# A two-layer decoder on one core: self attention masked on VectorE with row sums from ScalarE, earlier loads at five stage heads, and another order in the quantised layer

**Trace summary.** How to read it: one execution, slowest core, us unless ns; L and a number is a source line. 1 busy time by engine, 2 the same in 40 slices (tenths; PEclk the granted TensorE clock), 3 DMA queues, 4 the chain that set the end, 5 groups by cost and what they waited for, 6 DMA issues and landing times. The chain is left out here.

```text
span 3601.3 us, 106433 instructions
## 1 busy us (share of the span) xinstructions
PE 3094.3 (86%) x43162; PEld 2078.6 (58%) x43162; DVE 1996.9 (55%) x4770; ACT 1554.2 (43%) x3954; POOL 288.3 (8%) x992
## 2 busy tenths in 40 slices
PE   7877975567999999995988999999999999996898
PEld 4434542336766777662546667767776767673444
DVE  3776767774555555552215555555555555555454
ACT  2434544552222222222016666666666666663433
POOL 1001000000000000001000000000000000002222
PEclk9988997778999999997999999999999999998899
DMA  3002002001000000001013333333333333330100
GB/s 111 8 6 49 10 17 83 0 0 50 1 0 0 0 0 0 0 1 59 18 35 86 91 90 90 91 90 89 93 89 91 88 90 91 92 91 13 73 38 35
DMA packets 287909, 176.16 MB, mean 49 GB/s; under 512 B 23526, under 2 KB 277046, under 8 KB 287852
## 3 DMA queue, kind: packets, MB, share of 16 engines
q1 hardware_dynamic: 285100, 172.21, 16.2%
q0 software_dynamic: 2752, 3.18, 0.5%
HBM read 164.36 MB, written 14.16 MB: 50 GB/s over the span
## 5 line engine op out<-in xcount | busy, mean ns | idle before, releaser
L1954 PE MATMUL ps<-de_hg,st_at 128*32 128x128 f32 x16384 | 515.2, 274 | 0.3 <-DVE st_at L2116 0.3
L1954 PEld LDWEIGHTS ps<-de_hg,st_at 128*32 128x32 f32 x16384 | 423.8, 110 | 31.4 <-DVE st_at L2116 0.5
L2019 ACT ACTIVATE st_th<-ps,st_sw 128x128 f32<-128x128 f32 x1024 | 292.7, 368 | 239.0 <-PE ps L1926 239.0
L2099 DVE TENSOR_TENSOR st_th<-ps,st_sw 128x512 f32<-128x512 f32 x256 | 177.1, 692 | 158.4 <-PE ps L1926 158.4
L1366 PEld LDWEIGHTS ps<-sa_xt,w_wq 128*128 128x128 f32 x2048 | 234.1, 193 | 11.0 <-issue 9.2
L1366 PE MATMUL ps<-sa_xt,w_wq 128*128 128x128 f32 x2048 | 237.3, 277 | 1.9 <-ACT sa_xt L1482 1.9
L1437 PE MATMUL ps<-sa_wo,sa_ct 128*128 128x512 f32 x512 | 226.4, 601 | 13.1 <-issue 13.1
L1915 PE MATMUL ps<-st_hk,st_cwt 112*32 112x128 f32 x4096 | 164.7, 278 | 80.8 <-DMA st_hk<-padded_alignments 77.0
L1926 PE MATMUL ps<-st_fs,st_waf 32*128 32x128 f32 x4096 | 186.5, 296 | 13.4
L2377 PE MATMUL ps<-rf_wb,rf_sp 128*128 128x512 bf16 x768 | 177.0, 383 | 14.0 <-DVEq L2508 14.0
L1915 PEld LDWEIGHTS ps<-st_hk,st_cwt 112*32 112x32 f32 x4096 | 100.3, 109 | 145.7 <-ACT st_gt L2038 101.3
(11 more groups left out here) (402 smaller groups left out, 5696.1 us busy)
## 6 DMA issues: line engine op xcount, KB each, us to landing
st_hk<-padded_alignments SPq DMA_DIRECT2D x254, 448.0 KB, 3.6
X<-in_x_dram SPq DMA_DIRECT2D x16, 512.0 KB, 9.3
out_dram<-X SPq DMA_DIRECT2D x16, 512.0 KB, 2.7
w_wq<-in_Wq_perm_dram SPq DMA_DIRECT2D x1, 4096.0 KB
sa_wo<-in_Wo_perm_dram SPq DMA_DIRECT2D x1, 4096.0 KB, 13.0
gate_inputs<-dp_ro SPq DMA_DIRECT2D x16, 256.0 KB, 2.3
st_rin<-gate_inputs SPq DMA_DIRECT2D x128, 32.0 KB, 3.2
rf_wf<-in_weightT_dram SPq DMA_DIRECT2D x8, 512.0 KB, 8.2
```

Of the source, the lines that this page charges most:

```text
L1954: ins = pe.matmul(R[g][32 * q:32 * q + 32, :], at[g][:, b, :], hg[:, BG * g + b, q * P:(q + 1) * P], start=False, stop=(b == BG - 1), tile ...
L2019: ins = act.activation(th[g][:, b, :], sums(g, 0)[:, b // 2, (b % 2) * P:(b % 2 + 1) * P], ACT.Tanh, bias=sw[g][:, b:b + 1])
L2099: dve.tensor_tensor(th[g][:, 4:8, :].rearrange("p (k s) n -> p k s n", s=2), sums(g, 1).rearrange("p k (s n) -> p k s n", s=2), sw[g][:, 4 ...
```

**Old kernel.**

| What | Value |
|---|---|
| Profiled execution | 3603.31 us (span 3601.3 us) |
| TensorE / VectorE / ScalarE busy over the span | 86% / 55% / 43% |
| Self attention, about 835 to 1667 us: one tile | 50.18 us, TensorE busy 48.60 us |
| Quantised layer, about 540 to 835 us: one tile | about 17.2 us, TensorE busy 10.08 us, VectorE 13.74 us |
| Last output projection of self attention ends | 1667.65 us |
| First product of the decoder's preparation starts | 1706.64 us |
| Routed layer: first large product starts | 3354.61 us |

**Computes.**

```python
# quantised feed-forward (third block)
qg, sg = _dynamic_quant(x_flat, inv_gate)          # scale by row maximum, round
qu, su = _dynamic_quant(x_flat, inv_up)
gate_out = _quant_gemm(qg, sg, w_gate, s_wgate)
up_out = _quant_gemm(qu, su, w_up, s_wup)
inter = jax.nn.silu(gate_out) * up_out
inter = jnp.clip(inter, -SWIGLU_LIMIT, SWIGLU_LIMIT).astype(jnp.bfloat16)
qi, si = _dynamic_quant(inter, inv_inter)
out = _quant_gemm(qi, si, w_down, s_wdown)
# self attention (fourth block), 32 heads of 32, 8 key heads, 128 tokens
q = (resid @ Wq)...; k = (resid @ Wk)...; v = (resid @ Wv)...   # q, k rotated
att = jnp.einsum('bhgqd,bhkd->bhgqk', qg, k) / math.sqrt(D_HEAD)
att = jnp.where(causal[None, None, None], att, -jnp.inf)
probs = jax.nn.softmax(att, axis=-1)
ctx = jnp.einsum('bhgqk,bhkd->bhgqd', probs, v)
return out @ Wo
```

**Modification.** In self attention the mask products and the products with ones are gone. VectorE forms scale x score + mask per bank, then the negated maximum of each head; ScalarE takes one exponential per head, with the maximum as bias and the row sum as accumulator; VectorE divides the probabilities before they are turned. ScalarE copies the context. The output projection moves to banks 6 and 7, in halves. TensorE's order is changed. In the quantised layer the next tile's quantisation and projections come ahead of this tile's intermediate and down projection, and a tile's row is formed one tile later. In five stage heads loads are split, issued sooner, or waited for separately.

```diff
@@ self attention, TensorE @@
             def scores(pe, b, c):
...
-                for r in range(QD):
-                    pe.matmul(ps[:, r, :], ident16[:, :], mask16[:, :, :].rearrange("p g k -> p (g k)"), start=True, stop=False,
-                              skip_group_check=True)
                 for g in range(4):
                     for r in range(QD):
...
-                                        start=False, stop=True, tile_position=(32 * r, 0), skip_group_check=True)
+                                        start=True, stop=True, tile_position=(32 * r, 0))
...
-                for r in range(QD):
-                    ins = pe.matmul(ps[32 * r:32 * r + 32, 2 + c, :], ones[:, :], pt[:, r, :],
                                     start=True, stop=True, tile_position=(0, 32 * r))
...
                 def body(b, k, more, more2):
                     n0 = tp_base(b)
+                    scores(pe, b, 0)
                     if more:
                         project_q(pe, b + 1, 0)
-                    scores(pe, b, 0)
+                    scores(pe, b, 1)
                     if more:
                         project_q(pe, b + 1, 1)
-                    scores(pe, b, 1)
-                    for c in range(NC):
-                        turn_probs(pe, b, 0, n0, range(2 * c, 2 * c + 2))
-                        if more:
+                    turn_probs(pe, b, 0, n0)
+                    attend(pe, b, k, 0, n0)
+                    if more:
+                        for c in range(NC):
                             project_k(pe, b + 1, c)
-                    attend(pe, b, k, 0, n0)
-                    turn_probs(pe, b, 1, n0 + QD, range(QD))
+                        project_v(pe, b + 1)
+                    turn_probs(pe, b, 1, n0 + QD)
+                    attend(pe, b, k, 1, n0 + QD)
                     if more2:
                         turn_rows(pe, b + 2, n0 + 2 * QD)
-                    attend(pe, b, k, 1, n0 + QD)
-                    if more:
-                        project_v(pe, b + 1)
-                    project_out(pe, b)
+                    project_out(pe, b, not more)
@@ self attention, ScalarE @@
-                act.activation(v, v, ACT.Exp, scale=scale).then_inc(exp_done, 1)
+                    for g in range(4):
+                        h = 4 * r + g
+                        ins = act.activation(pr[:, c, h, :], pr[:, c, h, :], ACT.Exp, bias=nm[:, c, h:h + 1],
+                                             accum_out=sums[:, c, h:h + 1])
+                    ins.then_inc(exp_done, 1)
...
+                    exps(act, b, 0, range(QD))
                     if more:
                         keep_q(act, b + 1, 0)
-                    exps(act, b, 0)
+                    exps(act, b, 1, range(2))
                     if more:
                         keep_q(act, b + 1, 1)
                     keep_probs(act, b, 0, n0)
-                    exps(act, b, 1)
-                    keep_probs(act, b, 1, n0 + QD)
+                    exps(act, b, 1, range(2, QD))
+                    keep_context(act, b, 0)
                     if more:
                         keep_kv(act, b + 1, 1 - k)
+                    keep_probs(act, b, 1, n0 + QD)
+                    keep_context(act, b, 1)
@@ self attention, VectorE @@
-                link(dve.tensor_reduce(mx[:, :], src, AX, ALU.max))
-                dve.tensor_tensor(pr[:, c, :, :], src, mx[:, :].unsqueeze(2).broadcast_to([P, 16, P]),
-                                  ALU.subtract).then_inc(shifted, 1)
...
-                link(dve.reciprocal(rcp[:, :], ps[:, 2 + c, :]))
-                dve.tensor_tensor(ct[:, c, :], ps[:, 6, :], rcp[:, :], ALU.mult).then_inc(ctx_kept, 1)
+                for r in range(QD):
+                    dve.scalar_tensor_tensor(out=pr[:, c, 4 * r:4 * r + 4, :],
+                                             in0=ps[:, r, :].rearrange("p (g k) -> p g k", k=P), scalar=scale,
+                                             in1=mask[:, :].unsqueeze(1).broadcast_to([P, 4, P]),
+                                             op0=ALU.mult, op1=ALU.add).then_inc(masked, 1)
+                    if r:
+                        find_max(dve, b, c, r - 1)
+                find_max(dve, b, c, QD - 1)
...
+                    link(dve.reciprocal(inv[:, c, h], sums[:, c, h]))
+                    dve.tensor_tensor(pr[:, c, h, :], pr[:, c, h, :], inv[:, c, h].unsqueeze(2).broadcast_to([P, 4, P]),
+                                      ALU.mult).then_inc(normed, 1)
@@ quantised layer, TensorE: this block goes from the end of a tile's body to its start @@
+                    if has(b + 1):
+                        for n in range(3):
+                            turn_half(pe, b + 1, n)
+                        project(pe, b + 1, 0)
+                        turn_half(pe, b + 1, 3)
+                        project(pe, b + 1, 1)
                     pe.wait_ge(added_i, b + 1)
@@ first stage head; ident was third, behind w_down @@
+                    sp.dma_start(ident[:, :], a["ident"]).then_inc(id_load, 16)
+                    for q in range(4):
+                        sp.dma_start(X[:, q, :], a["x"][q]).then_inc(first_load[q], 16)
                     sp.dma_start(w_down[:, :, :], a["wdT"].rearrange("(k p) n -> p k n", p=P)).then_inc(wd_load, 16)
@@ decoder's preparation @@
-                    sp.dma_start(cx[:, :, :], a["ctx"].rearrange("b p n -> p b n")).then_inc(cx_load, 16)
+                    for c in range(4):
+                        sp.dma_start(cx[:, 4 * c:4 * c + 4, :], a["ctx"][4 * c:4 * c + 4].rearrange("b p n -> p b n")).then_inc(cx_load[c], 16)
@@ routed layer; the bias load goes behind the eight weight loads @@
-                pool.wait_ge(load, 16 * LOADS)
                 ln.start_pool(pool, Chain(pool, pool_seq))
```

More of the change, by code:

```diff
@@ L185, in stage_hydra @@
         w_load, x_load = s.sem("w_load"), [s.sem(f"x_load{c}") for c in range(CH)]
+        id_load, first_load = s.sem("id_load"), [s.sem(f"first_load{q}") for q in range(4)]
         with ExitStack() as inner:
@@ L201, in _ @@
                 def _(sp):
+                    sp.dma_start(ident[:, :], a["ident"]).then_inc(id_load, 16)
+                    for q in range(4):
+                        sp.dma_start(X[:, q, :], a["x"][q]).then_inc(first_load[q], 16)
                     sp.dma_start(w_down[:, :, :], a["wdT"].rearrange("(k p) n -> p k n", p=P)).then_inc(wd_load, 16)
                     sp.dma_start(bdown[:, :], a["b_down"]).then_inc(wd_load, 16)
-                    sp.dma_start(ident[:, :], a["ident"]).then_inc(wd_load, 16)
-                    for c in range(CH):
+                    for c in range(1, CH):
                         for q in range(4):
@@ L1003, in __init__ @@
         self.wd = t.sb("wd", [P, KF, HID], BF16)
-        self.loaded = t.sem("int_loaded")
+        self.inv = t.sb("inv", [P, 2, HID])
+        self.loaded, self.inv_loaded = t.sem("int_loaded"), t.sem("inv_loaded")
     def load(self, pool, a):
+        for n, src in enumerate(("inv_gate", "inv_up")):
+            pool.dma_start(self.inv[:, n, :], a[src].partition_broadcast(P)).then_inc(self.inv_loaded, 16)
         pool.dma_start(self.identb[:, :], a["ident"]).then_inc(self.loaded, 16)
@@ L1168, in body @@
                         stage16(act, b + 2, k)
-                    if has(b - 1):
-                        ln.apply(act, b - 1, 1 - k)
+                    if has(b - 2):
+                        ln.apply(act, b - 2, k)
+                    if has(b + 1):
+                        add_round(act, b + 1, 0)
+                        add_round(act, b + 1, 1)
+                        keep_gate(act, b + 1)
+                        keep_up(act, b + 1)
                     act.wait_ge(rci_done, b + 1)
@@ L1210, in _, with form_row @@
                 FIRST = 6
-                PER = 4 + 2 + 6 + 2 + ln.LINKS
+                ROWS = 2 + ln.LINKS
+                PER = 4 + 2 + 6 + ROWS
                 state = {"link": link}
+                def form_row(link, b, k):
+                    ln.wait_free(dve, b)
+                    dve.wait_ge(dn_done, b + 1)
+                    link(dve.scalar_tensor_tensor(out=ln.row[:, k, :], in0=ps[:, DN:DN + 2, :].rearrange("p a n -> p (a n)"),
+                                                  scalar=sc[:, 2 + k:3 + k], in1=swd[:, :], op0=ALU.mult, op1=ALU.mult))
+                    dve.sem_inc(dn_used, 1)
+                    link(dve.tensor_tensor(ln.row[:, k, :], ln.row[:, k, :], tile_of(b), ALU.add))
+                    ln.statistics(dve, link, k)
                 def body(b, k):
@@ L1222, in body @@
                     dve.sem_inc(gu_used, 1)
+                    if has(b + 1):
+                        for j in range(2):
+                            smooth(dve, link, b + 1, 1 - k, j)
                     dve.wait_ge(silu_done, b + 1)
@@ L1228, in body @@
                     find_scale(dve, link, vi[:, :], 2 + k, rci_done)
[L1229 to L1238, removed]
```

(77 more changed lines are left out.)

168 lines of the change are left out of this document (73 added, 95 removed).

**Predicted.** The prediction took TensorE to bound self attention and no engine to be full in the quantised layer. Its terms, 46 + 39 + 7 + 15 + 3 + 8 = 118 us, gave 3483 us, range 3452 to 3518 us.

**Outcome.** The edit saved 2.8% of the run time.

The changed kernel takes 3502.47 us (median of four, 3496.32 to 3504.24) against 3601.57 us for the kernel before on the same chip: a ratio of 0.9722, 95% interval 0.9705 to 0.9739. The profiled execution took 3504.24 us, its span is 3502.4 us, 98.9 us shorter than the one before.

The account below looks back on a forecast made before the run.

Parts of the forecast that it names:

- Self attention: Self-attention stage: without mask and ones products a TensorE-bound tile falls 2.9 us net to 47.3 us, 46 us in all.
- The feared way to a slower kernel: Self attention: one half's softmax chain outgrows two query projections; tile 58 us instead of 50, kernel 3655 us; slower 0.02.
- Quantised layer: Quantised layer: new order fills VectorE's and TensorE's mutual waits; tile from 17.20 to about 14.9 us, 39 us with head.
- The quantised layer's head: Start of the quantised layer: smoothing vectors loaded earlier give 5 us more, counted within the layer's 39 us.
- First stage: Head of the first stage: TensorE's first wait shrinks from 12.27 to about 5 us, a gain of 7 us.
- Decoder's preparation and recurrent head: Decoder: context wait overlapped with turning and halving no longer ahead of copies, 15 us; recurrent stage's loads, 3 us.
- Routed layer: Routed layer: the change there gives 8 us.

**Why the prediction was right as a whole and wrong in three of its terms.**

The forecast was 3483 us with a range of 3452 to 3518 us, and a fall of 118 us; measured were 3502.47 us, a fall of 99 us. The main cause of the fall is that TensorE, which bounds a self-attention tile, no longer does the mask products and the products with ones: putting only these back into the changed kernel, with nobody using them, raised its ratio to the kernel before from 0.9722 to 0.9864, which is 51 us of the 99, and the tile from 47.12 to 50.56 us.

- **Self attention, right in mechanism and nearly in size.** The prediction had TensorE bound the tile, with 3.9 us of products less, 1.1 us of waits less and 2.1 us of new waits for ScalarE's copies per tile, so a tile of 47.3 us. Measured: 3.56 us less busy time, 1.58 us of idle time gone and 2.08 us new, a tile of 47.12 us. The stage gave 53.6 us instead of 46: 16 tiles of 3.06 us less are 49.0 us, and the other 4.6 us lie at its ends, most of them in the last tile, which is 6.2 us shorter instead of 3.06; their cause was not isolated. With only this stage changed the kernel took 3552.85 us, 56.0 us under its kernel before.
- **The feared way to a slower kernel did not come, but for one tile of 16.** The chain of mask, maximum, exponential and division was to outgrow the two query projections. In the trace TensorE waits in the running tiles for ScalarE's copies of turned probabilities alone (22.7 + 15.2 us over the stage, the last tile with them), and VectorE is busy 25.85 us in a 47.12 us tile. Only in the last tile, with no query projection to hide the chain, did TensorE stand 5.1 us for the masking.
- **Quantised layer, right in direction, but half as much again was forecast as was measured.** The prediction took 17.20 us for a tile from one window and forecast 14.9 us bound by VectorE, 39 us with the head. By 15 tile intervals the mean went from 17.52 to 15.91 us; between the same TensorE products in the two traces the layer gave 24.0 us and the stretch with its head 2.5 us; with the old order alone put back the kernel took 25 us more. The step that failed is the unspoken one that the gate projection would keep its length. Its products took 603 ns instead of 393, since in the new order TensorE stands waiting for ScalarE's rounding ahead of them (75.1 us over the stage, in 31 waits) and the granted clock was 0.78 to 0.89 in windows of 15.3 us. The down projection became as much faster; what that was worth was not tried apart. With eight unused products put into that wait of every tile, the gate projection ran at full speed in three tiles, 1.90 us, and these took 14.7 us; in the twelve others it took 2.78 to 3.2 us and the tile 15.5 us on average. So the forecast of 14.9 us, bound by VectorE, holds where the clock is full. Eight products in 3.60 us (625.84 to 629.44 us of the changed kernel, granted clock 0.50) and eight in 1.90 us (622.62 to 624.52 us with the unused products, 1.00) are the two clock levels, 1.2 and 2.4 GHz. The Trainium skill, in "TensorE: Matmul & The Clock Gate" under "Wait — 56ns, not 53.3ns?", gives 426.7 ns from start to start for 512 columns at the lower level and 215.7 ns at the upper; the trace agrees: by an estimate from these figures, seven starts of 0.427 us and a last product of 0.63 us (634 ns in the trace at that level) make 3.62 us, seven of 0.216 us and one of 0.38 us make 1.89 us, and the groups took 3.60 and 1.90 us.
- **The quantised layer's head gave about 2.7 us instead of 5.** VectorE's wait of 5.21 us for the smoothing vectors went, but it then waited 2.47 us for ScalarE's bf16 copy of the rows, the next thing that ends last, and TensorE's wait ahead of its first turn fell from 15.64 to 12.90 us. The stretch that holds this head gave 2.5 us, but it varies as much without any change: with the old head it took 483.9 us in one trace and 479.7 in another.
- **First stage, wrong.** The prediction turned TensorE's earlier start into 7 us; the stretch became 0.4 us longer, and over the traces of five kernels that share the new head and two that share the old one it is 1.2 us shorter on average (last down product at 56.7 to 61.2 us against 59.7 and 60.8). TensorE did start at 5.39 instead of 12.27 us, but ScalarE waited 11.58 us on one semaphore for the down projection's weights and bias before its first copy, which needs neither, and the bias came last: it is 512 bytes, queued behind four row tiles and the weights, and landed 9.7 us after its issue instead of 3.5 us (7.2 to 9.7 us in the five traces). The Trainium skill, in "DMA: Bandwidth & Descriptors" under "Queues, rings and completion order", says that each DMA engine consumes its ring's descriptors in order; by that rule a small load waits for the large ones ahead, and the trace agrees with these landings. Then TensorE's first 16 down products ran at a granted clock of 0.76 and took 9.33 us instead of 7.11 us. With the wait moved to the first activation that uses the bias, the second group of turns started at 18.28 instead of 26.96 us, the products took 7.10 us, and the last down product stood at 52.5 us: 7 to 8 us under the old head, which is what had been forecast.
- **Decoder's preparation and recurrent head, right.** Forecast 15 + 3 us, measured 18.0 us, of which 14.0 us lie ahead of the preparation's first product (35.1 to 21.1 us after self attention's last one) and 4.0 us behind it. With the old loads and the old halving put back together the kernel took 19 us more by the ratios, and 16.8 us more in the stretch. The wait of 15.38 us became one of 10.24 us and three of 0.4 us, and the 11.40 us in which TensorE waited for copies queued behind ScalarE's halving are gone.
- **Routed layer, wrong in size.** Forecast 8 us, measured 0.7 us up to the first large product, 1.8 us within the stage. The rows were turned sooner, but what ended TensorE's longest wait of the head were the eight signs of the weights, and they went from one run of 7.67 us to pieces that wait for their loads and stop while ScalarE splits the first tile. With the split behind the signs TensorE's second turns came 2.0 us sooner and the first large product 1.2 us.

The misses in the heads have one form: a wait that ended last was taken as the whole price, and what ended last after it was not looked for. The miss in the quantised tile is another: a product's duration was taken as fixed while the wait ahead of it moved. Terms that were 27 us too high in all (quantised layer 12.5, first stage 7.4, routed layer 7.3) were in part offset by self attention, 7.6 us too low. That the time lies in the range owes something to this and to the 35 us above the forecast.

**What to carry to other kernels.**

Where one engine bounds the tile, work moved off it is worth its busy time there, even if the engines that take it over get busier by more (here TensorE lost 3.56 us and ScalarE gained 9.31 us per tile), as long as their chain stays hidden. For a load that is moved forward, list every engine's first wait of the stage and what each needs: a small tensor behind large ones, waited for by an engine that does not need it yet, ate nearly the whole gain here. When a new order moves an idle time of TensorE, look at which products stand behind it, because their duration can change too.

**What the runs showed of the hardware that I had not expected.**

- The penalty of the lower clock moved with the wait. In the quantised layer one group of 128 products was slow in each order: the down projection (604 ns) before, the gate projection (603 ns) after, and the down projection again (612 ns) with the old order put back. TensorE's long waits stood just ahead of the slow group each time: 78.6, 75.1 and 78.5 us over the stage.
- A wait early in a stage can cost TensorE twice. In the first stage it stood 4.92 us and then ran at a granted clock of 0.50 in the window from 14.0 to 17.8 us and 0.76 from 17.8 to 27.1 us; without that wait both were 1.00, and the second group of turns came 8.7 us sooner: 4.9 us of wait, 0.9 us of faster turns, 2.2 us of faster products, and 0.6 us because the rows had landed sooner. It does not always cost twice: in the five traces with this wait the 16 products took 9.33, 7.11, 9.98, 9.14 and 9.79 us, and the 7.11 stood behind a wait of 2.62 us, the 9.98 behind one of 1.96. What decides it stays open. In the three traces without the wait they took 7.10 to 7.11 us. The windows of the kernel after and of the one with the heads mended:

```profile
14.00:17.80 3.80, 2.83 (x13) 2.46 (x13) 0.69 (x1) 1.86 (x4) 0.00 (x0) 0.50 1.03 420
17.80:27.10 9.30, 9.30 (x18) 4.04 (x19) 0.00 (x0) 0.00 (x0) 0.00 (x0) 0.76 1.01 384
```

```profile
14.00:18.00 4.00, 4.00 (x11) 1.84 (x10) 0.00 (x0) 0.00 (x0) 0.00 (x0) 1.00 1.03 420
18.00:27.00 9.00, 8.02 (x44) 5.38 (x42) 2.77 (x4) 3.13 (x5) 0.00 (x0) 1.00 1.03 381
```

- A summed exponential of 128 columns is 389 ns and its read-out 189 ns, but they overlap: one follows another every 0.38 us, as in these rows of ScalarE after, so 32 of them cost about 12 us and not 18.

```profile
1225.53 0.39 ACT L1499 ACTIVATE sa_pr<-sa_pr,sa_nm 128x128 f32<-128x128 f32 x1
1225.82 0.19 ACT L1499 ACTIVATION_READ_ACCUMULATOR sa_pr<-sa_pr,sa_nm 128x1 f32 x1
1225.91 0.39 ACT L1499 ACTIVATE sa_pr<-sa_pr,sa_nm 128x128 f32<-128x128 f32 x1
```

- The recurrent loop, whose code is the same in all, took between 1352.2 and 1366.7 us from its first to its last filter product in the eight traces. What makes it vary was not tried; it is as large as the effects of a stage head, which were therefore read from their own stretches.
